# Turning query and key parts with bfloat16 transposes, eight heads in a bank

**Profile.** The page is one execution under the profiler, slowest core; times in us unless marked ns, Lnnn a source line. Parts: engine busy times, 40 slices in busy tenths (PEclk is TensorE's granted clock), DMA queues, the critical chain, the costliest instruction groups (busy, mean ns, idle before and its releaser), DMA issues.

```text
span 514.4 us, 12244 instructions; the slowest of 8 cores (509.6 to 514.4 us)
## 1 busy us (share of the span) xinstructions
PE 442.9 (86%) x4698; PEld 313.1 (61%) x4698; DVE 355.2 (69%) x934; ACT 301.6 (59%) x641; POOL 99.2 (19%) x106
## 2 busy tenths in 40 slices
PE   2668899999997789999987779989999997869844
PEld 2345566777776456666766646567686785754424
DVE  5478768668654886678876588886868767685621
ACT  1446657676654476567766468665765775525611
POOL 2554000005355250000032220000000513102000
PEclk9888979999877998799999799999999999998956
DMA  8001900000000400000000000000000000000000
GB/s 198 30 1 34 294 3 3 2 2 2 3 1 1 121 2 1 1 2 3 2 1 2 1 1 2 3 1 3 2 1 2 1 1 2 2 0 1 3 0 6
DMA packets 2639, 9.48 MB, mean 18 GB/s; under 512 B 652, under 2 KB 1292, under 8 KB 2435
## 3 DMA queue, kind: packets, MB, share of 16 engines
q1 hardware_dynamic: 2584, 8.71, 6.1%
HBM read 8.64 MB, written 0.07 MB: 17 GB/s over the span
## 4 chain that ended last, share of the span: by engine, by line
PE 71%; DVE 15%; ACT 6%; issue 4%; DMA 1%; SPq 1%; POOL 1%; ACTq 0%; DVEq 0%; POOLq 0%
PE ps L703 11%; PE ps L628 10%; PE ps L689 10%; PE ps L669 8%; PE ps L629 8%; PE ps L758 7%; PE ps L783 4%; PE ps L676 3%; DVE mx L976 3%; PE ps L768 3%; PE ps L770 3%; PE ps L712 2%; PE ps L624 1%; DVE k_rows L1143 1%; DVE k_parts L1137 1%
## 5 line engine op out<-in xcount | busy, mean ns | idle before, releaser
L976 DVE TENSOR_REDUCE mx<-ps 128x1 f32<-128x512 f32 (+1 forms) x208 | 129.1, 643 | 35.0 <-PE ps L669 33.8
L812 ACT ACTIVATE probs<-ps 128x512 f32<-128x512 f32 x208 | 116.4, 593 | 31.0 <-PE ps L689 28.4
L669 PE MATMUL ps<-k_rows,q_rows 96*128 96x512 bf16 (+1 forms) x208 | 75.5, 385 | 13.1 <-DVE k_rows L1143 7.8
L703 PE MATMUL ps<-probs,v_unit 128*32 128x128 f32 x1664 | 80.3, 285 | 3.0 <-ACT probs L812 1.6
L689 PE MATMUL ps<-q_rows,k_rows 98*128 98x128 bf16 x832 | 77.6, 225 | 4.0 <-ACT q_rows L804 1.7
L689 PEld LDWEIGHTS ps<-q_rows,k_rows 98*128 98x128 bf16 x832 | 56.0, 100 | 28.5 <-issue 7.7
L1184 POOL TENSOR_TENSOR rstd<-var,half 128x1 f32<-128x1 f32 x29 | 16.2, 559 | 295.0 <-DVE var L1037 225.5
L1089 DVE SCALAR_TENSOR_TENSOR hid<-hid,hid_x 128x640 f32<-128x640 f32 x50 | 41.2, 826 | 28.8 <-ACT hid L852 22.1
L628 PE MATMUL ps<-hT,main 128*128 128x128 f32 (+1 forms) x250 | 56.0, 308 | 4.7 <-ACT hT_tail L832 4.3
L1143 DVE TENSOR_SCALAR k_rows<-ps 96x512 bf16<-96x512 f32 x64 | 43.4, 682 | 19.8 <-PE ps L783 19.2
L804 ACT ACTIVATE q_rows<-ps 2x512 bf16<-2x512 f32 x68 | 40.1, 589 | 28.2 <-PE ps L676 27.3
(11 more groups left out here) (167 smaller groups left out, 624.8 us busy)
## 6 DMA issues: line engine op xcount, KB each, us to landing
main<-in_main SPq DMA_DIRECT2D x1, 2666.0 KB, 16.9
main<-in_main SPq DMA_DIRECT2D x3, 720.0 KB, 8.3
ada<-in_ada SPq DMA_DIRECT2D x4, 432.0 KB
main<-in_main SPq DMA_DIRECT2D x4, 216.0 KB
X<-in_x SPq DMA_DIRECT2D x1, 288.0 KB, 4.8
ada_tail<-in_ada_tail SPq DMA_DIRECT2D x4, 54.0 KB
tail<-in_tail SPq DMA_DIRECT2D x3, 72.0 KB
tail<-in_tail SPq DMA_DIRECT2D x1, 180.2 KB
```

The source lines that it names most:

```text
L669: pe.matmul(bank[:, 0:width], q_rows[0:MROW, h, tile_cols(t)], keys[0:MROW, h, 0:width], start=True, stop=True).then_inc(max_psum, 1)
L703: last = pe.matmul(ps[OC * i:OC * (i + 1), OUTB, g * P:(g + 1) * P], v_unit[l % 2][:, kt, g * G + i, :], probs[:, n % RING, i, :], start=( ...
L812: act.activation(flat(probs[:, n % RING]), ps[:, KEYB + bank % 2], ACT.Exp).then_inc(key_read, 1)
L976: dve.tensor_reduce(mx[:, t, part, step[3]:step[3] + 1], scores[:, 0:width], AX.X, ALU.max).then_inc(max_read, 1)
```

**Timings so far.**

| | before |
|---|---|
| time, median of 3 runs | 521.61 us (518.17 to 539.56) |
| span of the profiled execution, slowest core | 514.4 us |
| TensorE busy | 442.9 us, 86% |
| VectorE busy | 355.2 us, 69% |
| ScalarE busy | 301.6 us, 59% |
| GpSimd busy | 99.2 us, 19% |
| mean granted TensorE clock, slowest core | 0.921 of full speed |
| chain that ended last | PE 71%, DVE 15%, ACT 6%, issue 4% |
| line of the key copies (DVE k_rows L1143) in that chain | 1% |

**Computes.**

```python
h = modulate(norm(x), shift, scale)
q, k, v = split(h @ W_qkv + b_qkv)            # 16 heads, 9 numbers each
q, k = norm_heads(q), norm_heads(k)           # layers 1 and 3 only
scores = einsum('blhd,bmhd->bhlm', q * 9 ** -0.5, k)
o = einsum('bhlm,bmhd->blhd', softmax(scores), v)
x = x + gate * (o @ W_proj + b_proj)
x = x + gate2 * mlp(modulate(norm(x), shift2, scale2))
```

**Patch.** The products with the identity become transposes, whose output has the type of their input, bfloat16. A bank then holds 1024 elements a partition, so eight heads are turned into one bank, and one copy fetches them. The steps `rows_q` and `rows_k` are now two for each tile in place of four, and their durations in `PARTS` are changed; all waits on them follow.

```diff
+SPANS = 2
+SPAN = H // SPANS
+def span(g):
+
+    return g * G // SPAN
-    "rows_q": (("PE", 0.25), ("ACT", 0.55)), "rows_k": (("PE", 0.29), ("DVE", 0.65)),
+    "rows_q": (("PE", 0.5), ("ACT", 0.98)), "rows_k": (("PE", 0.5), ("DVE", 0.68)),
...
-        for g in range(NG):
-            put(("rows_k", l, t, g), last(("split_k", l, t)), following("row", last(("rows_k", l, t, g))))
+        for s in range(SPANS):
+            put(("rows_k", l, t, s), last(("split_k", l, t)), following("row", last(("rows_k", l, t, s))))
             if queries:
-                put(("rows_q", l, t, g), last(("split_q", l, t)), following("query", last(("rows_q", l, t, g))))
+                put(("rows_q", l, t, s), last(("split_q", l, t)), following("query", last(("rows_q", l, t, s))))
...
-                queries, keys = last(("rows_q", l, t, g)), last(("rows_k", l, kts[-1], g))
+                queries, keys = last(("rows_q", l, t, span(g))), last(("rows_k", l, kts[-1], span(g)))
...
+        def span_rows(rows, t, s):
+            return rows[0:MROW, s * SPAN:(s + 1) * SPAN, tile_cols(t)]
+
+        def halves(bank):
+
+            return bank.bitcast(BF16)
...
-                    for i in range(G):
-                        last = pe.matmul(bank[0:MROW, i * P:(i + 1) * P], parts[:, g * G + i], identb[:],
-                                         start=True, stop=True)
+                    for i in range(SPAN):
+                        last = pe.transpose(halves(bank)[0:MROW, i * P:(i + 1) * P], parts[:, s * SPAN + i], identb[:])
...
-                    act.activation(group_rows(q_rows, 0, MROW, *step[2:]),
-                                   ps[0:MROW, KEYB + n % 2].rearrange("p (h q) -> p h q", h=G), ACT.Copy).then_inc(key_read, 1)
+                    act.activation(span_rows(q_rows, *step[2:]),
+                                   halves(ps[0:MROW, KEYB + n % 2]).rearrange("p (h q) -> p h q", h=SPAN),
+                                   ACT.Copy).then_inc(key_read, 1)
...
-                    dve.tensor_scalar(group_rows(k_rows[l % 2], 0, MROW, *step[2:]),
-                                      ps[0:MROW, MAXB + n % 2].rearrange("p (h q) -> p h q", h=G), 1.0, None,
-                                      ALU.mult).then_inc(max_read, 1)
+                    dve.tensor_copy(span_rows(k_rows[l % 2], *step[2:]),
+                                    halves(ps[0:MROW, MAXB + n % 2]).rearrange("p (h q) -> p h q", h=SPAN)
+                                    ).then_inc(max_read, 1)
```

More of the change, by code:

```diff
@@ L184, in chain_pre @@
         also((("xT", l, t, 0), "PE"), following("projected", (tail, "PE")))
-        put(qkv, xT, following("rows", (("rows_k", l, t, NG - 1), "PE"), 2),
-            following("queries", (("rows_q", l, t, NG - 1), "PE"), 2) if queries else None,
+        put(qkv, xT, following("rows", (("rows_k", l, t, SPANS - 1), "PE"), 2),
+            following("queries", (("rows_q", l, t, SPANS - 1), "PE"), 2) if queries else None,
             following("first_rows", (("rows_k", l, t, 0), "PE"), 2 if l == 0 else 1))
@@ L226, in chain_post @@
         return put(("add", l, t), last_fc2, last(("gate", l, 1)))
-    start = last(("rows_k", 0, NT - 1, NG - 1))
+    start = last(("rows_k", 0, NT - 1, SPANS - 1))
     for l in range(LAYERS):
-        ready = last(("rows_k", 1, NT - 1, NG - 1)) if l == LAST else start
+        ready = last(("rows_k", 1, NT - 1, SPANS - 1)) if l == LAST else start
         for i in range(2):
@@ L610, in until_rows @@
             def until_rows(l, tiles, queries_of, g):
-                pe.wait_ge(key_read, use(KEY_BANKS, "rows_q", l, queries_of, g) + 1)
-                pe.wait_ge(max_read, use(MAX_BANKS, "rows_k", l, tiles - 1, g) + 1)
+                pe.wait_ge(key_read, use(KEY_BANKS, "rows_q", l, queries_of, span(g)) + 1)
+                pe.wait_ge(max_read, use(MAX_BANKS, "rows_k", l, tiles - 1, span(g)) + 1)
             def turned_bank(kinds, bank, read, *step):
@@ L771, in _ @@
                 if kind in ("rows_q", "rows_k"):
-                    t, g = step[2:]
+                    t, s = step[2:]
                     _, q_parts, k_parts, _ = projected(l, t)
```

**Outcome.** Change in run time: +6.5%.

The changed kernel takes 551.9 us (median of 4 runs, 550.17 to 553.93), against 519.89 us for the kernel before beside it. The ratio is 1.065, with a 95% interval of 1.0566 to 1.0735: slower by 32 us.

The account below looks back on a forecast made before the run. The prediction took TensorE, busy 86% of the span, to bound the kernel. Halved waits for key copies (5 us) and lighter VectorE work at the boundaries (1 us) came off 521.6 us, giving about 516 us, range 508 to 524 us.

Parts of the forecast that it names:

- The sizes of the copies: Copies out of the banks: VectorE's 43.4 us become about 22, ScalarE's 29.8 us become 25, mostly off the path.
- the 0.7 taken: ScalarE's copies: slope of 0.7 ns an element between 144 and 512 elements, giving about 0.96 us a copy.
- That halves the 10.4 us of waits for the key copies, 5 us: TensorE's waits for keys: a tile's keys arrive after two copies, 1.4 us, not four, 2.7 us; saves 5 us.
- the 1 us for lighter work at the boundaries: VectorE around the boundaries: the quarter of its work that gets lighter gives perhaps 1 us more.
- the base of the sum, "521.6 - 6": Whole kernel: 521.6 us before, less 6 us of savings, gives about 516 us.
- The prediction's strongest case for a slower kernel, 532 us: Copies take 1.22 us; 26 query copies hold banks 0.4 us longer, costing 10 us; slower by over 2%: chance 0.08.

**Why the prediction was wrong.**

The prediction was 516 us, a gain of 6 us, and the measured time is 551.9 us, a loss of 32 us. The main cause is the order of work: the kernel plans the order of all its engines from its steps and their estimated durations, the change altered both, and the new order is worse. With the changed kernel's instructions run in the old order the time was 522.9 us, and with the old instructions run in the new order 574.2 us. With one scheduling priority of the changed kernel altered, and no instruction, it was 519.7 us.

What the new order does is read from the stretches between stores of tiles; no run changed only this. It pulls attention forward and leaves MLPs to run alone after it, so TensorE does 472 products between the first and the last store of layer 0, in place of 649 in the same 68 us, at a granted clock of 0.80 in place of 0.87. It then does 944 in place of 720 before the first tile of layer 1 is stored, which takes 94.6 in place of 67.4 us. At the end of layer 1 the work done is nearly equal (2778 and 2795 products) and the kernel is 29.7 us behind, half of it idle time and half longer busy time. These are the slowest cores; in the mean of all eight cores and over the whole span TensorE is idle for 18 us more and busy for 12 us more.

Point by point:

- The sizes of the copies were near. VectorE's copy of 1024 two-byte elements, forecast at 0.68 us, took 684 ns, and all of them 21.9 us (22 forecast); ScalarE's took 1013 ns (0.96 us forecast), 26.4 us in all (25 forecast), as the slope from 512 elements at 586 ns to 1024 at 1013 ns is 0.83 ns an element and not the 0.7 taken. The Trainium skill, in "VectorE: DVE Perf Modes", section "The perf-mode tier table (the rule you actually need)", says that a copy with a PSUM operand reaches at most twice the base rate; the trace agrees, as 1024 elements took what 512 float32 had taken, 684 and 682 ns.
- "That halves the 10.4 us of waits for the key copies, 5 us" was right of these waits and wrong of the time. With the new instructions in the old order they fell to 4.1 us, but waits for key parts, maxima and the hidden layer grew by 5.5 us, and TensorE's idle time was 70.7 us after 71.5 us. What one wait lost, others gained; that it is the same time handed on is a reading of these sums. The term of 5 us, and the 1 us for lighter work at the boundaries, measured nothing: 522.9 us in the old order, against 520.5 us. With the priority altered it was 519.7 us, but in an order that the kernel before was never run in.
- The step that failed, by about 32 of the 36 us, is the base of the sum, "521.6 - 6": it kept the order of the kernel before, put the new order at nothing, and subtracted from it. The diff changes two rows of the scheduler's table and halves the number of steps, so the base was not there to subtract from. In its place the runs showed an order that alone costs 29 us with the new instructions (522.9 to 551.9 us) and 54 us with the old ones (520.5 to 574.2 us).
- The prediction's strongest case for a slower kernel, 532 us, named the new order but priced only copies at the full 1.22 us and query copies that hold a bank 0.4 us longer. VectorE's copies were fast, and the bank hold was in the runs of 522.9 and 519.7 us without harm.

A rival for the slower clock was the transposes. The Trainium skill, in "TensorE: Matmul & The Clock Gate", section "Part 4: PE-mode transpose", states that a transpose does not count as TensorE activity in the way a product does. In the run with one priority altered all 464 products that became transposes are there, and the clock of its dies is no lower than in the kernel before, which had 0.925 and 0.926:

```profile
die 0 (median of its cores): 511.7 us, clock 0.928
die 1 (median of its cores): 513.0 us, clock 0.929
```

And with the old instructions in the new order, without one of these transposes, the dies had 0.886 and 0.881. So at this share, 464 of 4698 products, the runs show no effect of the rule, and the changed kernel's 0.896 and 0.898 come with its order. The levels of that clock are 1.2 and 2.4 GHz; the fractions here are means of stretches at both.

What stays open: the runs do not separate the part of the new durations from that of the fewer steps. The scheduler's own lengths say that neither alone keeps the old plan: 446.1 us for the change with the old durations, 440.3 us for the kernel before with half of the new ones. These two were not run. Neither was the kernel before with the altered priority, so whether the new instructions gain anything where both kernels have an order made for them stays open. Nor is it shown why the new instructions are worth 22 us in the new order; a step of eight heads done as two of four also takes two banks there.

**What to carry to other kernels.**

Where a kernel derives its order of work from estimated durations, a change of one step can move all of them, as here: compare the planned order and its length before adding up savings, and test instructions and order apart, each with the other held. Here one digit of the table cost 23 us and one priority gave back 32, so a local improvement should be timed in the old order first, and then with other priorities. Waits that a trace puts down to one copy are not what a faster copy gives: here, with TensorE busy for 86% of the span, those waits fell by 6.3 us in the old order, others rose by 5.5 us, and the time did not fall.

**What the runs showed that was not expected.**

The scheduler's plan, which knows nothing of the clock, ranked four kernels nearly as the chip did: planned lengths of 421.2 (before), 423.6 (one priority altered), 439.4 (one digit changed) and 445.0 us (the change) were measured as 519.9, 519.7, 543.6 and 551.9 us, a ratio that stays between 1.227 and 1.240. A change of 0.01 us in one planned duration moved the time by 23 us. In the new order a sum and the squares of a tile on VectorE took 0.96 and 1.08 us, three times their 0.31 and 0.30 us, while GpSimd split queries. And in the order that waits more, the same 4698 products also took longer: in the mean of eight cores TensorE was idle for 18 us more and busy for 12 us more, at a granted clock of 0.896 and 0.898 in place of 0.925 and 0.926. That the waits bring the clock down is not shown: in the changed kernel it was 0.56 between 125 and 135 us, where TensorE was busy for 8.85 of 10 us.
